# Weights loaded during the preceding stage, eight expert slots and loops in the last stages

**Profiler page.** One profiled execution on the slowest core, in us unless ns is written; L12 is line 12 of the kernel. 1 busy time (PEld: TensorE's weight loads), 2 busy tenths in 40 slices (PEclk: granted clock), 3 DMA queues, 4 the chain that ended last, 5 costly groups with the idle time before them and its releaser, 6 DMA issues. The chain is left out here.

```text
span 4677.8 us, 57925 instructions
## 1 busy us (share of the span) xinstructions
PE 3975.8 (85%) x21463; PEld 2576.9 (55%) x21463; DVE 2854.9 (61%) x4125; ACT 2252.7 (48%) x4040; POOL 2062.2 (44%) x1028
## 2 busy tenths in 40 slices
PE   8999999999968999799999189999999996994661
PEld 4444444444427777665666077777777775781220
DVE  2553563554533222246878699999999997583115
ACT  1332332333332222234454299999999997331110
POOL 4330331321101221102222399999999997431230
PEclk8999999999979999899999599999999998996885
DMA  3122211221130101122222322312231212556997
GB/s 117 46 55 64 73 35 57 73 66 41 40 121 25 37 18 37 58 99 89 102 87 93 109 101 73 109 52 94 73 109 48 98 37 74 195 196 215 290 292 238
DMA packets 186774, 448.57 MB, mean 96 GB/s; under 512 B 18209, under 2 KB 19873, under 8 KB 185985
## 3 DMA queue, kind: packets, MB, share of 16 engines
q1 hardware_dynamic: 164016, 376.33, 24.2%
q0 software_dynamic: 18256, 60.19, 4.5%
q10 hardware_dynamic: 4224, 8.39, 0.5%
HBM read 266.31 MB, written 127.94 MB: 84 GB/s over the span
## 5 line engine op out<-in xcount | busy, mean ns | idle before, releaser
L1417 POOL TENSOR_TENSOR sc_hb<-sc_w,sc_b_all 128x2048 f32<-128x2048 f32 x256 | 1157.5, 4556 | 34.0 <-DMA sc_b_all<-bc_d 17.0
L1451 ACT ACTIVATE sc_decay<-sc_dt,sc_a_neg 128x512 f32<-128x512 f32 x1024 | 826.3, 807 | 38.0 <-DVE sc_hb L1556 33.7
L1441 ACT ACTIVATE sc_h_T<-sc_turn,sc_c_col 128x512 f32<-128x512 f32 x1024 | 816.6, 798 | 2.6 <-PE sc_turn L1489 2.0
L1489 PE MATMUL sc_turn<-sc_ident,sc_hb 128*128 128x128 f32 x4096 | 660.0, 284 | 119.0 <-ACT sc_h_T L1441 54.9
L1489 PEld LDWEIGHTS sc_turn<-sc_ident,sc_hb 128*128 128x128 f32 x4096 | 442.0, 141 | 346.8 <-ACT sc_h_T L1441 220.1
L1556 DVE TENSOR_TENSOR_SCAN sc_hb<-sc_decay,sc_hb 128x512 f32<-128x512 f32 x512 | 603.0, 1217 | 12.7 <-POOL sc_hb L1417 6.2
L1556 DVE TENSOR_TENSOR_SCAN sc_hb<-sc_decay,sc_state,sc_hb 128x512 f32<-128x512 f32 x512 | 609.0, 1265 | 0.4 <-issue 0.3
L1495 PE MATMUL sc_y_acc<-sc_ident,sc_h_T 128*128 128x128 f32 x4096 | 598.6, 273 | 0.0
L343 ACT ACTIVATE at_probs<-at_sc_T 128x512 f32<-128x512 f32 (+3 forms) x768 | 328.2, 501 | 349.7 <-PE at_sc_T L431 291.7
L1495 PEld LDWEIGHTS sc_y_acc<-sc_ident,sc_h_T 128*128 128x128 f32 x4096 | 478.4, 141 | 0.1
L518 DVE TENSOR_REDUCE at_part_max<-at_misc 128x1 f32<-128x512 f32 (+3 forms) x512 | 277.4, 585 | 129.0 <-PE at_misc L401 80.0
(11 more groups left out here) (257 smaller groups left out, 6987.2 us busy)
## 6 DMA issues: line engine op xcount, KB each, us to landing
ex_w<-in_w SPq DMA_DIRECT2D x32, 1536.0 KB, 11.3
sc_b_all<-bc_d SPq DMA_DIRECT2D x32, 1024.0 KB, 12.3
ex_w<-in_w SPq DMA_DIRECT2D x32, 768.0 KB, 15.0
at_q_st<-at_high SPq DMA_DIRECT2D x128, 128.0 KB, 3.4
sz_d<-fr_sz SPq DMA_DIRECT2D x64, 256.0 KB, 2.0
xs_d<-fr_xs SPq DMA_DIRECT2D x64, 256.0 KB, 2.0
dt_d<-fr_soft SPq DMA_DIRECT2D x64, 256.0 KB, 2.1
sc_dt<-dt_d SPq DMA_DIRECT2D x16, 1024.0 KB, 5.1
```

The source lines that it names most:

```text
L1417: pool.tensor_tensor(hb[:, n % STATE_SLOTS], w[:, i % 2], b_all[:, i // 2, n].unsqueeze(1).broadcast_to([P, GROUP, CHUNK]), ALU.mult)\
L1441: act.activation(h_T[:, (n * BLOCKS + k) % TURN_SLOTS], turn_b[k % 2][:], ACT.Copy, scale=c_col[:, i // 2, k, n:n + 1]).then_inc(h_T_done, 1)
L1451: act.activation(decay[c % 2][:], dt[:, i % 2, c], ACT.Exp, scale=a_neg[:, i % 2 * GROUP + c, n:n + 1]).then_inc(decay_done, 1)
L1489: last = pe.transpose(turn_b[k % 2][:, c], hb[:, n % STATE_SLOTS, c, k * P:(k + 1) * P], ident[:])
```

**Starting point.**

| what | value |
|---|---|
| median of 3 runs | 4675.94 us (4671.53 to 4683.64) |
| profiled execution | 4679.54 us, its span 4677.8 us |
| TensorE (matmul) busy | 3975.8 us, 85% |
| VectorE, ScalarE, GpSimd busy | 2854.9, 2252.7, 2062.2 us |
| mean granted TensorE clock | 0.932 of full speed |
| instructions | 57925 |
| bytes moved by DMA | 448.57 MB, 96 GB/s in the mean |
| the 8 last slices of 40 | DMA busy tenths 56556997, 196 to 292 GB/s |

**Reference program.**

```python
x = layernorm(x + attention(x, Wq, Wk, Wv, Wo))      # 16 heads of 32, rotary, causal
# feed-forward, h = 1408
def quantize(w): return clip(round(w / (mean(abs(w)) + 1e-8)), -1, 1)
x1, x2 = x @ quantize(w1).T, x @ quantize(w2).T
x = layernorm(x + (sigmoid(x1) * x2) @ quantize(w3).T)
# selective scan, 1024 channels, 16 states
xz = einsum('ed,bld->bel', in_proj_w, x); u, z = split(xz, 2)
u = silu(causal_conv(u, conv_w) + conv_b)             # 4 taps
dt_low, Bm, Cm = split(x_proj_w @ u, [128, 144])
delta = softplus(dt_proj_w @ dt_low + dt_proj_b)
y = selective_scan(u, delta, -exp(A_log), Bm, Cm) + u * D
x = layernorm(x + out_proj_w @ (y * silu(z)))
# mixture of 64 experts, the best 8 for each token, at most 64 tokens an expert, F = 192
h = silu(xg @ w1[e].T) * (xg @ v1[e].T);  y = h @ w2[e]
x = layernorm(x + scatter_add(y * weight))
```

**Change tried.** A tile of 48 KB a partition (`shared`) spans attention, feed-forward and front. Attention's query, key and value weights, its transposed input and a raw tile lie in it, and after their last use in the last batch `w1` and `w2` are loaded there; the feed-forward loads the front's weight into it once its third weight is quantised. Two expert slots span the route and expert phases, and the first two pairs are loaded in the route phase after its first and second batch. The expert phase has eight slots. Iterations that were written out (`for ... in range`) become loops of the engine (`Fori`) in feed-forward, front, route and experts, while the route's queue of SyncE is written out. The zeros that the route phase stores come from a smaller tile, read with a broadcast.

```diff
+HELD = []
+SHARED = 12288
+def part(shared, start, size, shape, **sizes):
+    return shared[:, start:start + size].rearrange(shape, **sizes)
+def attention_phase(*attention):
+    HELD.append(attention)
...
-        w_q, w_k, w_v, w_o = (sb(n, [P, KD, D]) for n in ("w_q", "w_k", "w_v", "w_o"))
+        w_q, w_k, w_v = (part(shared, i * KD * D, KD * D, "p (k o) -> p k o", k=KD) for i in range(3))
+        x_T = part(shared, 3 * KD * D, KD * S, "p (k t) -> p k t", k=KD)
+        raw = part(shared, 3 * KD * D + KD * S, 2 * S, "p (a t) -> p a t", a=2)
+        w_o = sb("w_o", [P, KD, D])
...
                         if not (last and g + 2 >= GROUPS):
                             stack(b, g + 2)
+                        elif g + 2 == GROUPS:
+                            sp.wait_ge(low_done, 2 * B * GROUPS)
+                            for n, src in enumerate((w1T, w2T)):
+                                sp.dma_start(part(shared, n * KD * HID, KD * HID, "p (k o) -> p k o", k=KD),
+                                             src.rearrange("(k p) o -> p k o", p=P)).then_inc(next_loaded, 16)
...
+            sp.wait_ge(next_loaded, 32)
...
-        raw_w = sb("raw_w", [P, 2, KD * HID])
+        raw_w = part(shared, 0, 2 * KD * HID, "p (a w) -> p a w", a=2)
...
-            for i, (src, q) in enumerate(W):
-                if i == 2:
-                    for j in range(2):
-                        sp.dma_start(x_tok[:, j], x_p[0, j]).then_inc(x_loaded[j], 16)
-
-                    sp.wait_ge(quantized, 2)
-                sp.dma_start(raw_w[:, i % 2, :].rearrange("p (k o) -> p k o", k=q.shape[1]),
-                             src.rearrange("(k p) o -> p k o", p=P)).then_inc(w_load[i % 2], 16)
+            for j in range(2):
+                sp.sem_inc(w_load[j], 16)
+                sp.dma_start(x_tok[:, j], x_p[0, j]).then_inc(x_loaded[j], 16)
+            sp.wait_ge(quantized, 2)
+            sp.dma_start(part(shared, 0, KH * D, "p (k o) -> p k o", k=KH),
+                         w3T.rearrange("(k p) o -> p k o", p=P)).then_inc(w_load[0], 16)
+            sp.wait_ge(quantized, 6)
+            sp.dma_start(part(shared, 0, KD * 2 * DI, "p (k o) -> p k o", k=KD),
+                         ipT.rearrange("(k p) o -> p k o", p=P)).then_inc(next_loaded, 16)
...
-            for pair in range(0, CHUNKS // 2 - 1):
+            with pe.Fori(0, CHUNKS // 2 - 1) as pair:
                 turn(pair)
             turn(CHUNKS // 2 - 1, last=True)
...
-        soft = sb("soft", [P, 3, KC, CHUNK])
+        soft = part(shared, 0, 3 * KC * CHUNK, "p (a c t) -> p a c t", a=3, c=KC)
...
-            for cols, done in zip(COLS, w_loaded):
-                sp.dma_start(raw_w[:, :, cols], ipT.rearrange("(k p) o -> p k o", p=P)[:, :, cols]).then_inc(done, 16)
+            for done in w_loaded:
+                sp.sem_inc(done, 16)
...
-            for b in range(1, B):
+            with dve.Fori(1, B) as b:
                 turn(b)
...
+EARLY = 2
+def expert_slot(nc, ctx, s):
+    return (ctx.enter_context(nc.sbuf_tensor(f"ex_w13_{s}", [P, 2, KD, 2 * FF], F32)),
+            ctx.enter_context(nc.sbuf_tensor(f"ex_w2_{s}", [FP, 2, FK, D], F32)))
+def load_slot(engine, slot, w13, w2, n, done):
+    engine.dma_start(slot[0].rearrange("p i k f -> p i (k f)"), w13.rearrange("(n i) p f -> n p i f", i=2)[n]).then_inc(done, 16)
+    engine.dma_start(slot[1].rearrange("p i k f -> p i (k f)"), w2.rearrange("(n i) p f -> n p i f", i=2)[n]).then_inc(done, 16)
...
-            turn(0, first=True)
-            with sp.Fori(1, B - 1) as b:
-                turn(b)
-            turn(B - 1, last=True)
+            for b in range(B):
+                turn(b, first=b == 0, last=b == B - 1)
+                if b < EARLY:
+                    load_slot(sp, slots[b], w13, w2, b, slot_loaded)
...
-                    pool.dma_start(second[b], zeros[:]).then_inc(zeroed, 16)
-
-            for b in range(0, B - 1):
+                    pool.dma_start(second[b], zeros[:, 0:D].unsqueeze(1).broadcast_to([P, ZERO_ROWS, D])).then_inc(zeroed, 16)
+
+            with pool.Fori(0, B - 1) as b:
                 for h in range(HALVES):
                     split(b, h)
...
-TURN = 4
+TURN = 8
...
-            for s in range(TURN):
-                load(0, s, True)
+            for s in range(EARLY):
+                sp.sem_inc(w_loaded[s], 32)
+            for s in range(EARLY, TURN):
+                load_slot(sp, slots[s], w13, w2, s, w_loaded[s])
             with sp.Fori(1, PAIRS // TURN) as q:
                 for s in range(TURN):
-                    load(q, s)
+
+                    sp.wait_ge(down_done, q * TURN + s + 1)
+                    load_slot(sp, slots[s], w13, w2, q * TURN + s, w_loaded[s])
...
-            for q in range(0, PAIRS // TURN):
+            with pe.Fori(0, PAIRS // TURN) as q:
                 def turn(s):
                     n = q * TURN + s
```

More of the change, by code:

```diff
@@ L54, in end, with attention_body @@
         self.nc.all_engine_barrier()
-def attention_phase(nc, x, xT, wqT, wkT, wvT, woT, cos, sin, x1):
+HELD = []
[4 more added lines that the diff above has]
+    HELD.append(attention)
+def attention_body(nc, x, xT, wqT, wkT, wvT, woT, cos, sin, x1, w1T, w2T, shared):
     PIECES = [(h, qt, k0, min(BANK, (qt + 1) * P - k0)) for h in range(HG) for qt in range(QT)
@@ L136, in attention_phase @@
         sb, ps, sem = ph.sb, ph.ps, ph.sem
-        w_q, w_k, w_v, w_o = (sb(n, [P, KD, D]) for n in ("w_q", "w_k", "w_v", "w_o"))
+        w_q, w_k, w_v = (part(shared, i * KD * D, KD * D, "p (k o) -> p k o", k=KD) for i in range(3))
+        x_T = part(shared, 3 * KD * D, KD * S, "p (k t) -> p k t", k=KD)
+        raw = part(shared, 3 * KD * D + KD * S, 2 * S, "p (a t) -> p a t", a=2)
+        assert 3 * KD * D + KD * S + 2 * S == SHARED
+        w_o = sb("w_o", [P, KD, D])
         cos_t, sin_t = sb("cos", [P, S]), sb("sin", [P, S])
@@ L141, in attention_phase @@
         ones = sb("ones", [P, DH])
-        x_T = sb("x_T", [P, KD, S])
         v_all = sb("v_all", [P, QT, D])
-        raw = sb("raw", [P, 2, S])
         high, low = sb("high", [P, 2, S], F32R), sb("low", [P, 2, S], F32R)
@@ L161, in attention_phase @@
         loaded, tables_loaded, more_loaded, const_made = (sem(n) for n in ("loaded", "tables_loaded", "more_loaded", "const_made"))
-        x_T_loaded = sem("x_T_loaded")
+        x_T_loaded, next_loaded = sem("x_T_loaded"), sem("next_loaded")
         misc_full = sem("misc_full")
@@ L574, with ffn_phase, ffn_body @@
 Q_EPS = 1e-8
-def ffn_phase(nc, x1, w1T, w2T, w3T, x2):
+def ffn_phase(*ffn):
+    HELD.append(ffn)
+def ffn_body(nc, x1, w1T, w2T, w3T, x2, ipT, shared):
     with ExitStack() as ctx:
@@ L604, in ffn_phase @@
             sem(n) for n in ("const_made", "w_loaded", "abs_done", "sum_done", "mean_done", "below_done", "quantized"))
-        w_load = [sem(f"w_load{i}") for i in range(2)]
+        w_load, next_loaded = [sem(f"w_load{i}") for i in range(2)], sem("next_loaded")
         x_loaded, stored = [sem(f"x_loaded{i}") for i in range(2)], [sem(f"stored{i}") for i in range(2)]
@@ L649, in _ @@
                 sp.wait_ge(stored[j], 16 * (CHUNKS // 2))
+            sp.wait_ge(next_loaded, 16)
         @block.gpsimd
@@ L658, in _ @@
                                pattern=[[-1, P]], channel_multiplier=1).then_inc(const_made, 1)
-            for pair in range(0, CHUNKS // 2):
+            with pool.Fori(0, CHUNKS // 2) as pair:
                 c = 2 * pair
@@ L710, in _ @@
             magnitudes(2)
-            for pair in range(0, CHUNKS // 2 - 1):
+            with act.Fori(0, CHUNKS // 2 - 1) as pair:
                 turn(pair)
@@ L851, in _ @@
             quantize(2)
-            for pair in range(0, CHUNKS // 2 - 1):
+            with dve.Fori(0, CHUNKS // 2 - 1) as pair:
                 turn(pair)
@@ L863, with front_phase, front_body @@
 OUT = 4
-def front_phase(nc, x2, ipT, conv_w, conv_b, xpT, dpT, dp_b, xs_d, sz_d, dt_d, bc_d):
+def front_phase(nc, x2, ipT, *front):
+    ffn, attention = HELD.pop(), HELD.pop()
+    with nc.sbuf_tensor("shared", [P, SHARED], F32) as shared:
+        attention_body(*attention, ffn[2], ffn[3], shared)
+        ffn_body(*ffn, ipT, shared)
+        front_body(nc, x2, *front, shared)
+def front_body(nc, x2, conv_w, conv_b, xpT, dpT, dp_b, xs_d, sz_d, dt_d, bc_d, shared):
     TURN, X, Z, DT = 0, KD, KD + 1, KD + 2
@@ L1122, in _ @@
             turn(0, first=True)
-            for b in range(1, B):
+            with act.Fori(1, B) as b:
                 turn(b)
@@ L1193, in _ @@
             turn(0, first=True)
-            for b in range(1, B):
+            with pe.Fori(1, B) as b:
                 turn(b)
@@ L1595, in first_keys, with route_phase, route_body @@
             dve.match_replace(keys, eight, keys, 0.0).then_inc(cleared, 1)
-def route_phase(nc, yg_d, x2, opT, rwT, keys, xw_d, acc_d, key_d):
+EARLY = 2
[5 more added lines that the diff above has]
```

(35 more changed lines are left out.)

**Estimate beforehand.** Stages each bounded by another engine, with full stops between; bytes pace the experts. Gains of 9, 7 and 16 us less 8 for loops and 2 for traffic, about 22 net, gave 4654 us, 8 times in 10 between 4634 and 4678.

**After the run.** New time over old: 0.9964, so close to no change.

The kernel takes 4654.83 us in the median of 20 runs (4637.96 to 4673.95), the kernel before 4670.22 us in as many. The ratio is 0.9964, with a 95% interval of 0.9955 to 0.9973: some 17 us less, with 4 us either way. The two medians lie 15.4 us apart, within that interval.

The account below looks back on a forecast made before the run.

Parts of the forecast that it names:

- losses of 10 us: Feed-forward, front and route: 8 us lost to loops, plus 2 us to extra traffic in the route.
- Feed-forward, forecast 9 us: Feed-forward start: with w1 and w2 already loaded the first magnitude pass begins at once, and the chain moves up about 9 us.
- Front, forecast 7 us: Front start: the preload takes the weights off the chain, transposes still wait for tokens; products come some 7 us earlier.
- Experts, forecast 16 us net: Expert phase: bytes set the pace; 16 us from two moved pairs, 5 us from a filled gap, less a 5 us tail.
- two pairs moved out: Experts: two pairs loaded in the route stage take 4.7 MB at 298 GB/s, 16 us, off the phase.
- a filled gap: Experts: eight slots fill the gap of DMA share 0.45 at 4280 to 4290, worth 5 us.
- the term of the tail: End of the expert phase: more pairs left to compute when the last weights land, a loss of perhaps 5 us.
- Loops, forecast 8 us of loss: Feed-forward, front and route together: branches and waits counted in registers cost 8 us.
- 2 us for traffic in the route: Route: the extra traffic of the early pairs costs 2 us.
- The forecast's rival: Four looped stages: register counting costs 0.1 us at some 500 waits, 50 us; kernel 4694 us; slower was given 0.12.

**Why the prediction came out at the right time, and where it was wrong.**

The forecast time, 4654 us, is within 1 us of the measured one, and the mechanism of the two stage starts was right. That the time came out is luck. The forecast rested on a gain of 16 us that isn't there and losses of 10 us of which about 1 is seen, so its net gain was some 5 us too large, and its starting time was 6 us too high.

**The main cause of the measured gain** is that two stages no longer wait at their start for weights. The feed-forward's first product came 41.1 us after the stage's start before and 32.8 us after; the front's 18.3 us and 10.5 us. Together that is 16.1 us, of a measured 17 (ratio 0.9964). With the two preloads and the loops of their stages, but route and experts as they were, the ratio to the kernel before was 0.9958 (0.9941 to 0.9975), as low as with the whole change. With the front's preload undone as well it was 0.9986 (0.9974 to 0.9998) and the feed-forward's start stayed at 32.6 us; with the feed-forward's undone in its place it was 0.9982 (0.9972 to 0.9992) and the front's start stayed at 10.9 us.

**Feed-forward, forecast 9 us.** Its start got 8.3 us shorter. The forecast was that the third weight still waits and the whole chain moves up, and that held: the third weight keeps its place behind the first quantised one, so the chain moved up as a whole: 8.8 us at the first magnitude pass, of which 0.4 us went into a longer transfer of the third weight (10.5 against 10.0 us).

**Front, forecast 7 us.** Its start got 7.8 us shorter. Before, the high parts of the tokens stood on ScalarE behind its passes over the weight; now those passes are done before the tokens come. As forecast the tokens (5.6 us from issue to first transpose) and their high and low parts are what is left.

**Experts, forecast 16 us net.** This was the wrong step. The forecast read a DMA share of 0.97 as "bytes set the pace", took 16 us for two pairs moved out and 5 us for a filled gap, and set against them a tail of "perhaps 5 us". The phase went from 355.4 to 352.9 us in the traces, within its spread of 10 us, and with route and experts put back the kernel was no slower (0.9958 against 0.9964). The traffic did end sooner, by some 28 us, more than the 21 forecast. What failed is the term of the tail, the work left once the weights have landed, which grew by 27 us and not 5, and the reason given for it, products left to compute: the 32 additions of a pair's rows to DRAM form a chain in which each waits for the one before, one per 10.3 to 10.7 us under the weights' traffic and one per 5.7 to 5.8 us without it. With eight slots and the early pairs the weights ran ahead of that chain, and 8 of these additions (scatters) were left when they had landed, in place of 4. The chain was shown by giving every second scatter a tensor of its own: the same bytes, and the phase fell from 352.9 to 331.0 us, the kernel's ratio from 0.9964 to 0.9911. In the kernel before, with four slots, the same edit left the phase at 351.5 us (ratio 0.9983, 0.9963 to 1.0002), because there the weights' traffic still ended at about 321 us of the phase with the DMA engines full (a share of 1.03). So both bounds lay at nearly the same time, and lifting one by the eight slots and the early pairs showed the other. The Trainium skill says in "DMA: Bandwidth & Descriptors", section "Queues, rings and completion order", that a DMA engine serves its queues in turn, a packet at a time; by that a scatter is stretched by a full weight queue but not put behind it, and the traces here agree: with one chain a scatter landed after 9.2 us and a weight load after 17.8 us in the median, with two chains after 10.8 and 31.1 us.

**Loops, forecast 8 us of loss, and 2 us for traffic in the route.** Wrong too. With the loops of the four compute engines written out again the ratio was 0.9966 against 0.9964, which puts their cost at -1 us with 9 us either way, though the program with loops executed 59856 instructions against 57859. The lengths of the stages are what speaks against 8 us: from the first product on, the feed-forward took 562.6 us in the mean with loops and 562.2 us without, the front 675.1 and 675.2 us, and the route's steady part, from its first row store to its seventh, took 169.3 us with loops and 168.6 us without. The forecast's rival, 0.1 us at each counted wait and 50 us in all, is ruled out by the same run. With the early pairs' 4.7 MB in it and its iterations written out, that steady part took 168.6 us as before, so the traffic cost nothing there. The whole route stage was 2.2 us longer after (293.5 against 291.3 us); 1.4 us of that fell before its first row store, where no early pair is loaded yet, and its cause stays open. The Trainium skill ("Advanced Engine Details and Errata", section "Control Flow Timing") puts an unconditional branch at about 51 ns and a compare-and-branch at about 108 ns. With up to 4 turns in each of the four looped stages that is an estimate of under 2 us on an engine, and the 0.7 us of the route agrees with it in size.

In sum the forecast was 9 + 7 + 16 - 8 - 2 = 22 us; the traces show 8.3 + 7.8, the 0.7 us of the route's loops, and nothing else that is told from their spread. It also started from the median of three runs, 4675.94 us, where twenty have 4670.22 us; so a net gain taken 5 to 7 us too large (22 against 17 by the ratio, 15.4 between the medians) met a starting point 6 us too high.

**What to carry to other kernels.**

A full DMA share says that the traffic has a bound, not that the phase ends with it: before moving bytes ahead, look for a row of transfers that each wait for the last, take its step with and without the traffic, and count how many are left when the traffic stops. Here loading further ahead paid only when that row was shortened too (20 us of the phase with two rows, none with one), and the sum of the two destinations, which the runs leave out, would have to be paid for. A second row needs a destination of its own: the Trainium skill ("DMA: Bandwidth & Descriptors", "Rules for kernel authors") has an accumulate read its destination and write it later with nothing held in between. No run here put two rows on one destination. At a barrier between stages, on the other hand, a weight loaded a stage ahead gave its wait back, 8.3 and 7.8 us here, up to the next input that was still loaded late.

**What the runs showed of the hardware.**

- A scatter of 128 rows of 2 KB with accumulation followed the one before after 5.7 to 5.8 us once the weights' stream had ended and 10.3 to 10.7 us while weights of 2304 KB a pair streamed at 280 to 300 GB/s.
- With four slots, a second chain raised the DMA share from 0.94 (mean of the windows of 20 us from 4282 to 4562) to 1.03 in the same stretch, and the stream still ended at about 321 us, against 323. The rate in those windows was 288 GB/s before and 289 with two chains: the share rose without more bytes being moved.
- Loops in place of written-out iterations in four stages: no cost found in the timed runs, to 0.2% either way; 0.7 us in 169 us of the route's steady part.
- The expert phase, the same text in four traces, took 352.3 to 362.3 us: of all stages it repeats worst, and a gain of a few us in it needs timed rounds.
